# The recurrent stage of a decoder on one core: C rows by DMA, scans in place in PSUM, the convolution on TensorE

**Trace summary.** One profiled execution on the slowest core, in us unless ns is written; L12 is line 12 of the kernel. 1 busy time (PEld: TensorE's weight loads), 2 busy tenths in 40 slices (PEclk: granted clock), 3 DMA queues, 4 the chain that ended last, 5 costly groups with the idle time before them and its releaser, 6 DMA issues. The chain is left out here.

```text
span 4833.1 us, 50752 instructions
## 1 busy us (share of the span) xinstructions
PE 4021.8 (83%) x16032; PEld 2221.6 (46%) x16032; DVE 3321.6 (69%) x5408; ACT 2032.4 (42%) x3374; POOL 2279.3 (47%) x1900
## 2 busy tenths in 40 slices
PE   6888888888888888859867887999968999966998
PEld 2233333333333333324432336888833444655898
DVE  4999999999999999983566645444445555155433
ACT  5666666656566666532333451111112444222100
POOL 6888888888888888840021112344330111000320
PEclk8999999999999999989977998999988999988899
DMA  2222222122222222210042311000051330000000
GB/s 82 66 63 78 66 73 63 64 80 71 68 66 75 68 71 66 66 43 18 0 104 35 47 19 56 16 27 27 1 146 49 52 55 14 9 15 1 27 19 30
DMA packets 223223, 240.90 MB, mean 50 GB/s; under 512 B 100481, under 2 KB 131516, under 8 KB 222716
## 3 DMA queue, kind: packets, MB, share of 16 engines
q1 hardware_dynamic: 222972, 237.82, 18.2%
HBM read 209.58 MB, written 25.69 MB: 49 GB/s over the span
## 5 line engine op out<-in xcount | busy, mean ns | idle before, releaser
L532 POOL TENSOR_TENSOR arena<-arena 128x512 f32<-128x512 f32 x1024 | 1279.3, 1272 | 276.4 <-DVE arena L818 269.4
L818 DVE TENSOR_TENSOR_SCAN arena<-psum,arena 128x512 f32<-128x512 f32 x1024 | 1275.8, 1246 | 80.5 <-POOL arena L532 40.0
L923 PE MATMUL psum<-arena,base 128*128 128x512 f32 x2048 | 1110.4, 642 | 252.6 <-DVE arena L793 246.7
L696 ACT ACTIVATE psum<-arena 128x512 f32<-128x512 f32 x1024 | 704.5, 689 | 761.8 <-DVE arena L818 758.5
L923 PEld LDWEIGHTS psum<-arena,base 128*128 128x128 f32 x2048 | 356.9, 196 | 891.8 <-DVE arena L793 738.1
L283 POOL TENSOR_TENSOR rounded<-arena,rounded 128x512 fp32r<-128x512 f32 (+2 forms) x181 | 315.4, 1748 | 802.5 <-DVE rounded L279 802.5
L793 DVE TENSOR_TENSOR arena<-arena,psum 128x512 f32<-128x512 f32 x1024 | 678.4, 663 | 0.0
L289 PE MATMUL psum<-rounded 128*128 128x256 f32 (+1 forms) x1728 | 562.0, 325 | 36.5 <-DVE arena L1743 16.9
L290 PE MATMUL psum<-rounded 128*128 128x256 f32 (+1 forms) x1728 | 561.6, 325 | 2.6 <-issue 2.6
L291 PE MATMUL psum<-rounded 128*128 128x256 f32 (+1 forms) x1728 | 560.8, 325 | 0.0
L1212 DVE TENSOR_REDUCE arena<-psum 128x1 f32<-128x512 f32 (+3 forms) x768 | 403.0, 554 | 186.7 <-PE psum L1275 124.7
(11 more groups left out here) (297 smaller groups left out, 5401.4 us busy)
## 6 DMA issues: line engine op xcount, KB each, us to landing
arena<-mb_b_rows SPq DMA_DIRECT2D x512, 256.0 KB, 3.1
arena<-L_ffn_w SPq DMA_DIRECT2D x34, 512.0 KB, 4.3
arena<-f_parts SPq DMA_DIRECT2D x96, 128.0 KB, 6.7
arena<-l_parts SPq DMA_DIRECT2D x96, 128.0 KB, 7.1
l_v<-arena SPq DMA_DIRECT2D x16, 512.0 KB, 3.7
arena<-l_v SPq DMA_DIRECT2D x32, 256.0 KB, 4.3
f_parts<-arena SPq DMA_DIRECT2D x24, 256.0 KB, 2.4
l_parts<-arena SPq DMA_DIRECT2D x24, 256.0 KB, 2.3
```

The lines of the kernel that those rows point to most:

```text
L532: eng.tensor_tensor(drive[:, u % RD, :], dtu[:, g % 2, m, :], b_sb[:, v % RB, :], ALU.mult)\
L696: eng.activation(ps[:, DECAY + u % 2, :], dt[:, g % 2, m, :], ACT.Exp, scale=a_neg[:, g // 4 % 2, m, n:n + 1]).then_inc(decay_ready, 1)
L818: eng.tensor_tensor_scan(h[:, u % RH, :], ps[:, DECAY + u % 2, :], drive[:, u % RD, :], first, ALU.mult, ALU.add).then_inc(scanned, 1)
L923: mm = eng.matmul(ps[:, Y + u % 2, :], sh.ident, hc[:, u % RW, :], start=False, stop=n == NS - 1)
```

**Starting point.**

| what | us |
|---|---|
| median of 3 runs | 4841.61 |
| lowest and highest | 4836.28, 4870.25 |
| the profiled execution | 4834.84 |
| its span in the profile | 4833.1 |
| from the first scan of the recurrent stage to its last | 70.1 to 2122.3 |

**Reference program.**

```python
h = _layer_norm(x, norm_w[i], norm_b[i])
u, z = split(h @ in_w, 2)                       # 512 channels each
conv = cb + sum(up[:, k:k + L, :] * cw[:, k] for k in range(4))
u = silu(conv)
dbl = u @ xw                                    # 64 + 16 + 16 columns
dt = softplus(dbl[..., :64] @ dtw + dtb)
Bm, Cm = dbl[..., 64:80], dbl[..., 80:]
A = -exp(A_log)                                 # (512, 16)
# for each time step: h = exp(dt * A) * h + dt * u * Bm ;  y = sum_n h * Cm
y = (y + u * Dp) * silu(z)
x = x + y @ ow
```

**Modification.**

- **C by DMA.** B's and C's rows are stored together, and one DMA for two units brings back both, 512 KB instead of 256 (`load_rows`). `spread`, the bf16 parts and the selection matrix go.
- **Scans in place.** The decays have four PSUM banks instead of two, and the scan writes over its decay there; `h` in SBUF goes. `weigh` reads the state from PSUM and C from SBUF. The next decay for a bank waits for `weighted` (four units back) instead of `scanned` (two back). The ring of products `hc` is 6 deep instead of 8, and `weigh` waits for `added_up` of the unit 6 back. A DMA buffer is free after `weigh` instead of after the drive. The carry is one ACT copy for each unit, out of PSUM, just before the decay that overwrites it, and that decay waits for the copy.
- **Convolution on PE.** POOL builds 16 diagonal matrices of the taps once for each block (at start, and then at p = 16 to 19 of segments 3, 7 and 11); `convolve` is four accumulating fp32 matmuls for each `m`. ACT's `tap` is now only the copy, and `gate_u` reads the convolution from PSUM, one silu for each `m`.
- **Order.** The statistics, `deviation` and `normalize` of segment f stand at the end of segment f-2 instead of at the start of f-1. The other pieces stand at these p:

| piece (engine) | before | after |
|---|---|---|
| turn (PE) | 10, 12 | 0, 2 |
| rows (ACT) | 14, 16 | 3, 5 |
| out_projection (PE), add_out (DVE) | 23, 27 and 30, 34 | 4, 6 and 8, 10 |
| in_projection of u (PE) | 15, 17, 19, 21 | 9, 11, 13, 15 |
| tap / copy_u (ACT) | 21, 23, 25, 27 | 12, 14, 16, 18 |
| convolve | DVE 21, 23, 25, 27 | PE 18, 20, 28, 30 |
| gate_u (ACT) | 28, 32 | 26, 36 |
| x_projection (PE), rows_of_x (ACT) | 33 and 40 | 38 and 43 |
| dt_projection (PE) | 39 to 45 | 42 to 48 |
| step, exponential (ACT) | 44 to 51 | 47 to 54 |
| in_projection of z (PE) | 47 to 53 | 50 to 56 |
| copy_z (ACT), gate_z (ACT) | 53 to 59 and 60 | 55 to 61 and 62 |
| statistics, aggregate, shifts (DVE) | 1 to 4, 5, 7 | 50 to 53, 54, 57 |
| deviation, normalize (ACT) | 6, 9 to 12 | 55; 58, 60, 62, 63 |

The core of the diff:

```diff
-            eng.dma_start(b_sb[:, v % RB, :], b_rows[f % 2, n:n + 1, :].broadcast_to([P, BANK])).then_inc(b_in[v % RB], 16)
+            rows = bc_rows[f % 2].rearrange("(k n) s -> n k s", k=2)[n:n + 1]
+            eng.dma_start(bc_sb[:, v % RB], rows.broadcast_to([P, 2, BANK])).then_inc(bc_in[v % RB], 16)
...
-            if u >= 2:
-                eng.wait_ge(scanned, u - 1)
-            eng.activation(ps[:, DECAY + u % 2, :], dt[:, g % 2, m, :], ACT.Exp,
+            if u >= ND:
+                eng.wait_ge(weighted, u - ND + 1)
+                before, m0, n0 = of_unit(u - ND)
+                if before % 2 == 0:
+                    eng.activation(carry[:, n0, m0:m0 + 1], state(u)[:, BANK - 1:BANK], ACT.Copy).then_inc(carried, 1)
+                    eng.wait_ge(carried, before // 2 * UNITS + (u - ND) % UNITS + 1)
+            eng.activation(ps[:, DECAY + u % ND, :], dt[:, g % 2, m, :], ACT.Exp,
...
-            eng.tensor_tensor_scan(h[:, u % RH, :], ps[:, DECAY + u % 2, :], drive[:, u % RD, :], first,
+            eng.tensor_tensor_scan(state(u), state(u), drive[:, u % RD, :], first,
...
-            eng.tensor_tensor(hc[:, u % RW, :], h[:, u % RH, :], ps[:, C_BANK + u // 2 % 2, :], ALU.mult).then_inc(weighted, 1)
+            if u >= RW:
+                eng.wait_ge(added_up, u - RW + 1)
+            eng.tensor_tensor(hc[:, u % RW, :], state(u), bc_sb[:, u // 2 % RB, 1, :], ALU.mult).then_inc(weighted, 1)
...
+        def convolve(f, m):
+            k = use(f, CV + m)
+            eng.wait_ge(taps_ready, f // 4 * (M * KC) + (m + 1) * KC)
+            if m == 0:
+                eng.wait_ge(head_ready, f + 1)
+            wait_taken(eng, use(f, UP + m))
+            wait_bank_free(eng, k)
+            for tap in range(KC):
+                mm = eng.matmul(bank(k), tap_diag[:, m, tap, :], u_in[:, m, tap:tap + BANK], start=tap == 0, stop=tap == KC - 1)
+            mm.then_inc(front_done, 1)
```

More of the change, by code:

```diff
@@ L611, in rows_of_x @@
             if f:
[L612 to L629, removed]
+                eng.wait_ge(bc_stored, 16 * f)
+            eng.activation(dt_low[0:R, :], ps[0:R, FRONT + k % NF, :], ACT.Copy)
+            eng.activation(bc[0:32, :], ps[R:R + 32, FRONT + k % NF, :], ACT.Copy).then_inc(taken[k % NF], 1)
         def step(f, m):
@@ L668, in scalar @@
         decays_of(0)
[L669 removed]
+        eng.wait_ge(zeros_ready, 1)
         eng.activation(u_in[:, :, 0:PAD], zeros, ACT.Copy).then_inc(head_ready, 1)
         for m in range(M):
[L672 removed]
+            copy_u(0, m)
         for half in range(2):
@@ L685, in scalar @@
         gate_z(0)
+        deviation(1)
+        for t in range(TS):
+            normalize(1, t)
         eng.wait_ge(a_ready, 1)
@@ new lines, in scalar @@
+            eng.activation(ps[:, DECAY + u % ND, :], dt[:, g % 2, m, :], ACT.Exp,
+                           scale=a_neg[:, g // 4 % 2, m, n:n + 1]).then_inc(decay_ready, 1)
+            if f + 1 < SEGS:
+                if p == 55:
+                    deviation(f + 1)
+                elif p in (58, 60, 62, 63):
+                    normalize(f + 1, (58, 60, 62, 63).index(p))
+            if f < SEGS:
+                if p in (3, 5):
+                    rows(f, (p - 3) // 2)
+                elif p in (12, 14, 16, 18):
+                    copy_u(f, (p - 12) // 2)
+                elif p == 26:
@@ L804, in vector @@
         shifts(0)
-        for m in range(M):
-            convolve(0, m)
+        eng.wait_ge(xn_ready, TS)
+        for t in range(TS):
+            statistics(1, t)
+        aggregate(1)
+        shifts(1)
         for u in range(SEGS * UNITS):
@@ L823, in vector @@
                 weigh(u - 1)
-            if f < SEGS:
-                if 1 <= p < 5:
-                    statistics(f, p - 1)
-                elif p == 5:
-                    aggregate(f)
-                elif p == 7:
-                    shifts(f)
-                elif p in (21, 23, 25, 27):
-                    convolve(f, (p - 21) // 2)
-            if g > 0 and p in (30, 34):
-                add_out(g - 1, (p - 30) // 4)
+            if f + 1 < SEGS:
+                if 50 <= p < 54:
+                    statistics(f + 1, p - 50)
+                elif p == 54:
+                    aggregate(f + 1)
+                elif p == 57:
+                    shifts(f + 1)
+            if g > 0 and p in (8, 10):
+                add_out(g - 1, (p - 8) // 2)
         weigh(SEGS * UNITS - 1)
@@ L909, in tensor @@
             in_projection(0, 0, m)
+        for m in range(M):
+            convolve(0, m)
         x_projection(0)
```

253 lines of the change are left out of this document (92 added, 161 removed).

**Outcome.**

| | before | after |
|---|---|---|
| median of 4 runs, us | 4846.58 | 4785.51 |
| lowest to highest | 4836.28 to 4870.25 | 4762.27 to 4812.17 |
| the profiled execution | 4834.84 | 4812.17 |
| first scan to last scan of the stage, in the profile | 2052.2 | 1997.1 |
| last scan to the end of the span | 2710.8 | 2742.5 |

What follows compares the result with a forecast made beforehand. DVE was taken to set the pace of the recurrent stage. From the profiled 4834.8 us, - 134 - 39 + 116 + 10 - 4 gave 4784; half of the median's 7 us excess was added: 4787 us, range 4710 to 4875.

Steps and rivals of the forecast that it cites:

- convolutions leave DVE: Recurrent stage: 60 convolutions, four of 9.0 us together in each of 15 segments, leave DVE's path, 134 us less.
- old waits for ACT go: Recurrent stage: the 39 us that DVE's scans wait for ACT go as they stand; new waits are counted afresh.
- new waits, even segment: DVE waits walked through p = 4 to 63 of an even segment: 9.3 us in each of eight segments.
- new waits, odd segment: The same in odd segments, where DVE is slower and no carry copies stand between: 6.2 us in each of seven.
- The walk: Unit-by-unit count of when DVE waits for PE or ACT in a segment; 116 us of new waits in all.
- the handovers hide: Rival: PE is less late than walked, only gate_z's wait stays, 77 us less, 4710 us; chance 0.20.
- PE is the bound by its busy time: Rival: PE, busy 117 of 125 us a segment, sets the pace; 90 us more, 4877 us; chance 0.12.
- two-sided bound of 0 to 0.12: Extra time in us for each scan writing PSUM instead of SBUF; 0 taken, 0.12 at most.
- upper end of the rival: Rival that the scan in PSUM is dearer: 0.12 us a unit, 118 over 1024 units, 4860 us; chance 0.16.
- I put 3 us on each: POOL in segments 3, 7 and 11, where 16 tap diagonals fall at p = 8 to 19: 10 us in all.
- I take 4 us earlier: Start of the stage: the first scan, which waited for POOL, comes 4 us earlier.
- 2.4 or 2.6 us in hand: How far ACT's decays may run late before DVE's scan waits: 2.4 us in even segments, otherwise 2.6.

Runs made afterwards that it cites:

- e6: Kernel before, with one convolution tap of three on DVE and two left out of the result; stage 1965.1 us against 2052.2, median 4754.79.
- e1: Kernel after, with ACT's copy_u at p = 15, 17, 19, 21 instead of 12 to 18; stage 1960.9 us against 1997.1, median 4746.56.
- e3: Kernel after, with statistics, aggregate, shifts at p = 28 to 36 and deviation, normalize at 35 to 41; stage 1965.9 us against 1997.1, median 4758.83.
- e8: e7 with normalize at p = 41 to 44, the fourth convolution at 34 and what follows one to three units later; stage 1953.0 us, median 4735.14.
- e2: Kernel after, with PE's third and fourth convolutions at p = 26 and 28 instead of 28 and 30; stage 1993.0 us against 1997.1.
- e7: Kernel after with the edits of e1 and e3, and add_out at p = 10 and 12 instead of 8 and 10; stage 1930.8 us, median 4721.00.
- e4: Kernel after, with each DMA bringing B's row alone and weigh multiplying by it, C left out; stage 1995.7 us against 1997.1, median 4793.46.
- e5: Kernel after, with three PSUM banks for states and decays instead of four; stage 2096.8 us against 1997.1, median 4878.23, ratio to before 1.0058.

**Why the prediction was right.**

The median came out at 4785.5 against 4787 forecast. That it came so near is luck: the ratio is known to half a per cent, some 24 us, the part behind the stage moves by as much, and within the stage errors of 3 to 12 us in both directions largely cancelled. By steps, in the stage:

| step | forecast, us | measured, us |
|---|---|---|
| convolutions leave DVE | -134 | -134: no row of them is left on DVE, and e6 shows for two of three taps that they lay on its path |
| old waits for ACT go | -39 | -39 |
| old waits for POOL in the first segment (p = 15, 17) go | not in the sum | -3 |
| new waits, even segment | 9.3 | 8.8 in segment 4 (7.6 to 9.2) |
| new waits, odd segment | 6.2 | 5.7 in segment 5 (5.4 to 6.7) |
| new waits, all | +116 | +110 |
| scan into PSUM | 0 | 0 (1.13 start to start) |
| weigh | 0 | +12 (663 to 675 ns, 1024 units) |
| POOL in segments 3, 7, 11 | +10 | 0 |
| first scan | 4 earlier | 0.8 later |
| stage, first scan to last | -47 | -55 |

**The walk.** Eight waits of segment 4 (0.17, 0.66, 1.58, 0.92, 0.71, 1.87, 0.17, 2.71) stand against 0.6, 1.8, 1.1, 0.5, 2.0, 0.3 and 3.0 walked; the first, at p = 4, I had not seen, 6.1 us over the stage. The others are at the places named, with the engine named. e1 moved the copies, and the waits at p = 13 and 17 went. e3 moved the normalizing, and the wait of scan 63 fell by more than half; what is left, 1.24 us, I put down to the silu of `z` with its table loads, which was not tried apart. e8 moved a convolution behind the gates, and the gates' waits went. For the gates the walk's number was right, but my reading of it, that moving both convolutions two units ahead would do, failed in e2. The rival that the handovers hide is out, and so is that PE is the bound by its busy time: PE holds DVE at a few places and is idle between them.

**The scan in PSUM.** 1251 ns mean against 1246, and 1.13 us to the next start in both. The two-sided bound of 0 to 0.12 lay at its lower end, where the taps' 755 against 748 ns had put it. The Trainium skill's extra 62 cycles for a PSUM source (VectorE: DVE Perf Modes, the TRN2 errata) do not carry over to a destination. For sources the trace shows 663 to 675 ns when weigh's first source went to PSUM and its second left it; no run here has a weigh without PSUM. (The upper end of the rival is mis-multiplied in the prediction: 0.12 over 1024 units is 123, not 118.)

**Where it was off.** The step "I put 3 us on each" for POOL was wrong: no scan of the stage waited for a drive. DVE's own new waits gave POOL the time: in e7, where most of them are gone, POOL holds DVE for 1.5 to 1.8 us in each of the three segments. The step "I take 4 us earlier" was wrong, since it followed POOL alone. POOL's first drive did start 6.7 us earlier, at 62.05 instead of 68.72, but the first scan now waited for ACT, which does the silu of `z`, deviation and normalize for segment 1 before its first decay at 70.24; the first scan started at 70.9. Weigh's 12 us were not in the sum. Nor were the 2.8 us of old waits for POOL. The small DVE pieces moved by some 2 us in all: `shifts` takes 0.8 us on the mean at its new place and took 0.57, while the statistics for segment 1 are now done before the first scan. So the sum of the steps is -134 - 39 - 3 + 110 + 12 = -54, for -55 measured. The DMA share was forecast near 0.4 and is 0.52, and a 512 KB transfer lands in 4.8 us at the median, where 4.3 was taken; e4 shows that neither cost the stage anything.

**The fourth bank** was in the forecast only as 2.4 or 2.6 us in hand. e5 shows that it decided the sign: one bank less costs 100 us, most of it (92 us) in waits for ACT.

**What to carry to other kernels.**

Where a busy engine's list holds a copy of another engine's result ahead of what the bounding engine needs next, place the copy late enough that the result is there: three positions of it took away 33 us of waits here, with no work removed. Before moving work to an engine that seems idle, count that engine's work from where it had last caught up to each point at which the bounding engine waits for it, not over the whole period. Where a list of waits names an engine, hold the start that waited against the ends of all its sources: in e7 the list named ACT where POOL was late. When a buffer is held through one more step, as a bank is by a scan in place, add a buffer in the same change; otherwise the gain goes into waits.

**What was not expected of the hardware.**

The part of the program behind the stage has the same instructions in all ten profiles, and took from 2696.0 us (e1) to 2745.7 (e4); before 2710.8, after 2742.5. The granted clock goes with it: its mean over that part is 0.89 in the two longest (2742.5 and 2745.7), 0.90 in e3 and e7 (2719.7 and 2718.2), and 0.91 in the other six. Over the whole of that part, the kernel after and e1, with PE busy for 2324 and 2277 us on the same 11974 instructions:

```profile
2068.00:4810.00 2742.00, 2324.45 (x11974) 1560.39 (x11974) 1306.68 (x2936) 745.74 (x1252) 518.43 (x492) 0.89 0.15 35
```

```profile
2033.00:4728.00 2695.00, 2277.37 (x11974) 1542.15 (x11972) 1305.74 (x2935) 744.47 (x1252) 517.30 (x492) 0.91 0.16 35
```

DVE, ACT and POOL are busy equally long in both; only PE differs, at a mean clock of 0.89 or 0.91 of 2.4 GHz. In the stage the clock is 0.97 or more in both kernels. The four executions of the kernel after, one and the same code, took 4762 to 4812 us at clocks of 0.942 to 0.930. So executions of this program differ by 1% for a reason that lies outside the change. What makes the clock fall more often in one execution than in another was not found. Whoever judges an edit of 1% by whole times needs many runs; the stage's length in the profile repeats much better, as e4 shows (1995.7 and 1997.1 with equal instruction lists).
